# Streams in groups of four and four, and the second group's expert tiles laid between the opening steps of the rope attention

### What does this kernel compute?

```python
x = x + L0_attn_a_ref(layernorm(x), ...)      # 4 layers, 16 heads of 8, alibi, causal
x = x + L0_ffn_ref(layernorm(x), ...)         # experts
x = x + L0_attn_b_ref(layernorm(x), ...)      # rope attention, causal
x = x + L0_ffn_ref(layernorm(x), ...)         # experts
# the experts: B, N, D = 8, 512, 128; E, F = 8, 512
top_v, top_i = jax.lax.top_k(-dist, 2)        # dist to 8 centroids, hyperbolic
top_w = jax.nn.softmax(top_v, axis=-1)
comb = jnp.sum(jax.nn.one_hot(top_i, E) * top_w[..., None], axis=2)
h = jax.nn.gelu(jnp.einsum('bnd,edf->bnef', x, W1) + b1, approximate=False)
y = jnp.einsum('bnef,efd->bned', h, W2) + b2
out = jnp.einsum('bne,bned->bnd', comb, y)
```

### What was edited?

The groups become four and four (23 tiles each). `tiles_order` is written anew: the tail steps go at 2.0 a half beside the first group, and the rope jobs' opening steps at 2.1 a half beside the second one, from its ninth half on. The second group's tiles use other PSUM banks (bank 4 for the transposes, banks 5 and 7 for `up`), and the result of `down` has one bank in place of two. In round 0 one stream is combined beside the tiles, three during the opening steps, and four in the rope jobs; gathers are issued two at a time at places of their own. In round 1 the four streams of the first group are combined beside the tiles, and four after them. What the cut leaves out of the diff is the same choice of bank in ScalarE's lines, a wait of VectorE that asks for four combined streams in place of eight, and the old place of a load that now stands in `finish`.

```diff
@@ -61,7 +61,7 @@
 BP_N = 6 * D
 MP_C, MP_WP, MP_BP, MP_B1, MP_N = 0, 8, 136, 137, 137 + 32
 
-STREAMS = (6, 2)
+STREAMS = (4, 4)
 GROUPS = len(STREAMS)
 TILE = 256
 CAPS = tuple(n * T for n in STREAMS)
@@ -73,8 +73,8 @@
 DEEP = 6
 CLEAR = N_ALIBI * H * T // D
 CLEARS = -(-sum(GROWS) // CLEAR)
-TAIL_LEAD, TAIL_RATE = 4, 1.5
-HEAD_LAG = 13
+TAIL_LEAD, TAIL_RATE = 4, 2.0
+HEAD_LAG, HEAD_RATE = 8, 2.1
 
 
 def _plain(eng):
@@ -188,7 +188,8 @@
         bankA, bankB = bank[0:3], bank[3:5]
         bankPV, bankF, bankR = bank[5], bank[6], bank[7]
         mT_ps = bankF[:, 0:T // 2].bitcast(BF16)
-        bankX, bankH, bankY = bank[0], bank[1:3], bank[3:5]
+        bankY = bank[3]
+        bankX, bankH = [bank[0], bank[4]], [bank[1:3], [bankPV, bankR]]
         bankT = [bankF, bankR]
         bankG = [bankF, bankR, bankF, bankR]
 
@@ -353,23 +354,29 @@
                 encoder(n // CHUNKS, n % CHUNKS)
             tiles_order(0, lambda n: encoder(ENC + n // CHUNKS, n % CHUNKS), tile, finish,
                         lambda n: rope(-2 + n // CHUNKS, n % CHUNKS))
-            for n in range(-2 * CHUNKS + 2 * GTILES[1] - HEAD_LAG, JOBS * CHUNKS):
+            for n in range(JOBS * CHUNKS):
                 rope(n // CHUNKS, n % CHUNKS)
             tiles_order(1, lambda n: rope(JOBS + n // CHUNKS, n % CHUNKS), tile, finish, None)
 
         def tiles_order(round_, tail, tile, finish, head):
             p = 0
-            for h in range(2 * ETILES):
+            for h in range(2 * GTILES[0]):
                 while p < min(2 * CHUNKS, TAIL_LEAD + TAIL_RATE * h):
                     tail(p)
                     p += 1
                 tile(round_, h // 2, h % 2)
-                q = h - 2 * GTILES[0]
-                if q >= 0:
-                    finish(round_, q)
-                    if head and q >= HEAD_LAG:
-                        head(q - HEAD_LAG)
+            n = 0
+            for q in range(2 * GTILES[1]):
+                while head and n < HEAD_RATE * (q - HEAD_LAG):
+                    head(n)
+                    n += 1
+                finish(round_, q)
+                h = 2 * GTILES[0] + q
+                tile(round_, h // 2, h % 2)
             finish(round_, 2 * GTILES[1])
+            while head and n < 2 * CHUNKS:
+                head(n)
+                n += 1
 
         ROPE_EACH = 4
 
@@ -407,9 +414,19 @@
             return GROUPS * (S // JOBS) + (S % JOBS >= STREAMS[0])
 
         ROUTE = ENC - JOBS
-        COMBINE_FROM, COMBINE_EVERY = (HEAD_LAG - 2, 7), 6
-        COMBINE = {4: (-2, 25), 5: (-2, 35), 6: (-1, 10), 7: (-1, 20)}
-        COMBINE_BESIDE = 4
+        COMBINE_FROM, COMBINE_EVERY, COMBINE_BESIDE = (7, 4), (6, 5), (1, STREAMS[0])
+        COMBINE = {1: (-2, 27), 2: (-1, 8), 3: (-1, 28), 4: (0, 28), 5: (1, 28), 6: (2, 28), 7: (3, 28)}
+        GATHER = {1: (-2, 15), 2: (-2, 36), 3: (-1, 16), 4: (0, 20), 5: (1, 20), 6: (2, 20), 7: (3, 20)}
+
+        def gather_buffer(S):
+            return 0 if 4 <= S < JOBS else S % 2
+
+        def gathers(S):
+            return sum(gather_buffer(n) == gather_buffer(S) for n in range(S + 1))
+
+        def beside(i):
+
+            return i >= GTILES[0]
 
         @block.tensor
         def _(pe):
@@ -514,7 +531,7 @@
                         if j > 0:
                             pe.wait_ge(a_used, CHUNKS * (b + j))
                         elif rope_job:
-                            pe.wait_ge(ey_added, ETILES)
+                            pe.wait_ge(ey_added, GTILES[0])
                     elif j > 0 or c >= 3:
                         pe.wait_ge(a_used, CHUNKS * (b + j) + c - 2)
                     Q, K, bk = QS[j % 2], KS[j % 2], bankA[c % 3]
@@ -529,6 +546,8 @@
                     pair, k = divmod(c, CPP)
                     if c == 0:
                         pe.wait_ge(m_loaded, 48 * (b + j + 1))
+                        if j == 0 and rope_job:
+                            pe.wait_ge(ey_added, ETILES)
                     if j > 0 or c >= 2:
                         pe.wait_ge(exp_done, CHUNKS * (b + j) + c - 1)
                     Q, K, bk = QS[j % 2], KS[j % 2], bankB[c % 2]
@@ -677,26 +696,32 @@
                 if n >= 1:
                     pe.wait_ge(exT_ready, n)
                 for h in range(2):
-                    last = nc.tensor.transpose(bankX[:, h * P:(h + 1) * P], xrows[i % DEEP][:, h, :], ident[:])
+                    last = nc.tensor.transpose(bankX[beside(i)][:, h * P:(h + 1) * P], xrows[i % DEEP][:, h, :], ident[:])
                 last.then_inc(ex_ready, 1)
 
             def up(round_, i):
                 n = round_ * ETILES + i
                 pe.wait_ge(exT_ready, n + 1)
+                if i == GTILES[0]:
+                    jobs = ENC + round_ * JOBS
+                    pe.wait_ge(slots_ready, JOBS * (round_ + 1))
+                    pe.wait_ge(ot_done, QUADS * jobs)
+                    pe.wait_ge(x_added, 2 * jobs - 1)
+                    pe.wait_ge(f_added, 2 * ENC - 1)
                 for ft in range(FT):
                     if n >= 1 and ft % 2 == 0:
                         pe.wait_ge(egelu_done, FT * (n - 1) + ft + 2)
-                    mm(bankH[ft // 2][:, (ft % 2) * TILE:(ft % 2 + 1) * TILE], W1[i % DEEP][:, ft * P:(ft + 1) * P],
+                    mm(bankH[beside(i)][ft // 2][:, (ft % 2) * TILE:(ft % 2 + 1) * TILE], W1[i % DEEP][:, ft * P:(ft + 1) * P],
                        xcols[n % 2], start=True, stop=True).then_inc(eh_ready, 1)
 
             def down(round_, i):
                 n = round_ * ETILES + i
                 pe.wait_ge(egelu_done, FT * (n + 1))
-                if n >= 2:
-                    pe.wait_ge(ey_added, n - 1)
+                if n >= 1:
+                    pe.wait_ge(ey_added, n)
                 for h in range(2):
                     for ft in range(FT):
-                        last = mm(bankY[n % 2][:, h * D:(h + 1) * D], hT[n % 2][:, ft, h * P:(h + 1) * P],
+                        last = mm(bankY[:, h * D:(h + 1) * D], hT[n % 2][:, ft, h * P:(h + 1) * P],
                                   W2[i % DEEP][:, ft, :], start=(ft == 0), stop=(ft == FT - 1))
                 last.then_inc(ey_ready, 1)
 
...
@@ -1070,11 +1095,11 @@
             def combine(S):
 
                 M = S % JOBS
-                dve.wait_ge(y_gathered[S % 2], 16 * 2 * TT * (S // 2 + 1))
+                dve.wait_ge(y_gathered[gather_buffer(S)], 16 * 2 * TT * gathers(S))
                 for k in range(2):
                     for t in range(TT):
                         row = xs[:, M * TT + t, :]
-                        last = v.scalar_tensor_tensor(out=row, in0=yg[S % 2][:, k * TT + t, :],
+                        last = v.scalar_tensor_tensor(out=row, in0=yg[gather_buffer(S)][:, k * TT + t, :],
                                                       scalar=wts[:, M, k, t:t + 1], in1=row,
                                                       op0=ALU.mult, op1=ALU.add)
                     if k == 0:
@@ -1278,7 +1303,7 @@
                 dve.wait_ge(ey_ready, n + 1)
                 if n >= 3:
                     dve.wait_ge(y_stored[n % 3], 16 * (n // 3))
-                v.tensor_tensor(yrows[n % 3], bankY[n % 2][:, 0:2 * D].rearrange("p (h d) -> p h d", h=2),
+                v.tensor_tensor(yrows[n % 3], bankY[:, 0:2 * D].rearrange("p (h d) -> p h d", h=2),
                                 B2[i % DEEP].unsqueeze(1).broadcast_to([P, 2, D]), ALU.add).then_inc(ey_added, 1)
 
             def tile(round_, i, half_tile):
@@ -1288,13 +1313,13 @@
                     add_bias(round_, i)
 
             def finish(round_, q):
-                S, at = divmod(q - COMBINE_FROM[round_], COMBINE_EVERY)
-                if at == 0 and 0 <= S < COMBINE_BESIDE:
+                S, at = divmod(q - COMBINE_FROM[round_], COMBINE_EVERY[round_])
+                if at == 0 and 0 <= S < COMBINE_BESIDE[round_]:
                     combine(round_ * JOBS + S)
-                if round_ == 0 and q == HEAD_LAG - 1:
-                    rope_ln()
+                    if round_ == 0:
+                        rope_ln()
                 if round_ == 1 and q == 2 * GTILES[1]:
-                    for S in range(JOBS + COMBINE_BESIDE, 2 * JOBS):
+                    for S in range(JOBS + COMBINE_BESIDE[1], 2 * JOBS):
                         combine(S)
 
             v.memset(bankPV[:], 0.0).then_inc(pv_clear, 1)
@@ -1427,23 +1452,25 @@
                         out=x_rows, out_offset=bass.IndirectOffsetOnAxis(ap=slots[:, S % JOBS, c:c + 1], axis=0),
                         in_=xnR[:, S % 2, c % TT, :], in_offset=None).then_inc(x_scattered[S % 2], 16)
 
-            def gather(S):
-                m = S % JOBS
-                if first_of_group(S):
-                    for n in range(3):
-                        done = S // JOBS * ETILES + (GTILES[0] if m == 0 else ETILES)
-                        pool.wait_ge(y_stored[n], 16 * len(range(n, done, 3)))
-                if S >= 2:
```

(56 more changed lines are left out.)

### What did one profiled run look like?

How to read it: one execution, slowest core, us unless ns; L and a number is a source line. 1 busy time by engine, 2 the same in 40 slices (tenths; PEclk the granted TensorE clock), 3 DMA queues, 4 the chain that set the end, 5 groups by cost and what they waited for, 6 DMA issues and landing times.

```text
span 2827.1 us, 52345 instructions
## 1 busy us (share of the span) xinstructions
PE 2443.6 (86%) x19582; PEld 1515.2 (54%) x19582; DVE 1870.4 (66%) x5205; ACT 1549.6 (55%) x2646; POOL 907.8 (32%) x1037
## 2 busy tenths in 40 slices
PE   3799999999999999999988888879856988898994
PEld 1345455555555554554555554469743544554984
DVE  6877777677777777777777777433147787884312
ACT  0366766666666667667665555634412544455452
POOL 6233233233233332332333332223352123223116
PEclk9799999999999999999999999989977999998997
DMA  4252333233233233233222221056832212112775
GB/s 108 74 156 89 100 100 97 91 99 111 81 100 114 79 102 108 85 97 106 86 69 61 60 70 42 13 158 197 240 108 65 69 58 67 54 54 78 212 220 162
DMA packets 158013, 285.56 MB, mean 101 GB/s; under 512 B 22264, under 2 KB 111992, under 8 KB 156024
## 3 DMA queue, kind: packets, MB, share of 16 engines
q1 hardware_dynamic: 149376, 264.23, 30.9%
q0 software_dynamic: 8384, 17.97, 2.3%
HBM read 227.33 MB, written 95.96 MB: 114 GB/s over the span
## 4 chain that ended last, share of the span: by engine, by line
PE 52%; DVE 21%; ACT 10%; POOL 8%; issue 5%; DMA 2%; SPq 1%; POOLq 0%; DVEq 0%; ACTq 0%
PE bank L559 9%; DVE mx L1182 8%; PE bank L523 7%; PE bank L537 7%; PE bank L689 4%; PE bank L699 4%; PE bank L631 4%; PE bank L620 4%; ACT big L781 4%; PE bank L525 3%; POOL xnR L1444 2%; PE bank L579 2%; PE bank L489 2%; POOL fp_sb L1444 2%; POOL big L1467 1%
## 5 line engine op out<-in xcount | busy, mean ns | idle before, releaser
L1182 DVE TENSOR_REDUCE mx<-bank 128x4 f32<-128x512 f32 x1600 | 1050.5, 685 | 422.2 <-PE bank L525 416.9
L781 ACT ACTIVATE big<-bank,mshift 128x512 f32<-128x512 f32 x1040 | 686.8, 688 | 435.0 <-PE bank L537 429.4
L523 PE MATMUL bank<-KS,QS 96*128 96x512 bf16 (+3 forms) x2560 | 703.1, 315 | 130.8 <-DVE mx L1182 83.8
L537 PE MATMUL bank<-QS,KS 99*128 99x512 bf16 (+3 forms) x2560 | 626.4, 306 | 21.9 <-ACT big L781 9.1
L783 ACT ACTIVATE big<-bank 128x512 f32<-128x512 f32 x560 | 327.7, 599 | 389.3 <-PE bank L542 383.4
L1467 POOL TENSOR_SCALAR_AFFINE_SELECT big<-big 128x768 f32<-128x768 f32 (+1 forms) x416 | 265.2, 661 | 790.8 <-ACT big L781 790.8
L523 PEld LDWEIGHTS bank<-KS,QS 96*128 96x128 bf16 x2560 | 258.6, 101 | 464.7 <-DVE mx L1182 263.2
L525 PE MATMUL bank<-mask_a,ident_b 128*128 128x128 bf16 x2560 | 501.9, 227 | 0.0
L559 PE MATMUL bank<-big,V 128*9 128x512 f32 (+3 forms) x5120 | 431.7, 442 | 15.3 <-POOL big L1467 13.1
L537 PEld LDWEIGHTS bank<-QS,KS 99*128 99x128 bf16 x2560 | 214.1, 100 | 157.6 <-ACT big L781 49.4
L525 PEld LDWEIGHTS bank<-mask_a,ident_b 128*128 128x128 bf16 x2560 | 260.4, 102 | 56.2 <-issue 33.3
(11 more groups left out here) (217 smaller groups left out, 3061.6 us busy)
## 6 DMA issues: line engine op xcount, KB each, us to landing
big<-e_pack SPq DMA_DIRECT2D x92, 578.0 KB, 4.4
QS<-part_scr SPq DMA_DIRECT2D x480, 96.0 KB
KS<-part_scr SPq DMA_DIRECT2D x480, 96.0 KB
part_scr<-parts SPq DMA_DIRECT2D x80, 384.0 KB, 2.5
x_rows<-in_alibi SPq DMA_DIRECT2D x47, 384.0 KB, 4.9
y_rows<-in_alibi SPq DMA_DIRECT2D x47, 384.0 KB, 5.3
big<-x_rows SPq DMA_DIRECT2D x92, 128.0 KB, 2.3
y_rows<-big SPq DMA_DIRECT2D x92, 128.0 KB
```

Source lines behind the costliest of these rows:

```text
L523: mm(bk[:, col:col + w], Q[0:ROW_MAX, hh, t * P:(t + 1) * P], K[0:ROW_MAX, hh, 0:w], start=True, stop=False)
L537: last = mm(bk[:, col:col + w], K[0:ROWS, hh, t * P:(t + 1) * P], Q[0:ROWS, hh, t * P:T], start=(n == 0 or b + j < CLEARED), stop=(b + j < ...
L781: A(dst, src, ACT.Exp, bias=mshift[:]).then_inc(exp_done, 1)
L1182: v.tensor_reduce(dst, src, axis=AX.X, op=ALU.max).then_inc(a_used, 1)
```

### How long did it take before?

| | before |
|---|---|
| median of 3 runs, us | 2825.43 |
| lowest and highest, us | 2822.45, 2827.89 |
| the profiled execution's own time, us | 2828.83 |
| its span, us | 2827.1 |
| TensorE matmul (PE) busy | 2443.6 us, 86% |
| VectorE (DVE) busy | 1870.4 us, 66% |
| ScalarE (ACT) busy | 1549.6 us, 55% |
| GpSimd (POOL) busy | 907.8 us, 32% |
| chain that ended last | PE 52%, DVE 21%, ACT 10%, POOL 8%, issue 5% |

### What was expected?

TensorE was taken as full in the expert tiles but idle between round 0's tiles and the rope jobs' attention, a stretch to fill. 2825 - 49 - 6 + 17 + 6 + 5 = 2798 us, range 2774 to 2830.

### What happened to the run time?

Slower: a run takes 0.8% more time than it did.

The changed kernel takes 2849.53 us (median of 9 runs, 2843.03 to 2852.96) against 2825.82 us (median of 10): ratio 1.008, 95% interval 1.0069 to 1.0091. It is slower by 23.7 us, where 27 us less had been forecast. Its profiled execution took 2846.0 us and has a span of 2844.3 us.

A forecast was written before the change was run, and what follows sets the result against it.

The forecast's parts named there:

- Opening steps between the tiles: Round 0's second group: 78 of 80 rope-job opening steps laid between its 46 halves fill TensorE's idle time; gain 49 us.
- the earlier first tile: Start of round 0: the first tile no longer waits for the sixth stream's scatter; gain 6 us.
- The 20 us that the forecast left for in-order waits: Before the second pass: of some 69 us, 20 stay for first gather behind its store, projections' loads, second pass's start.
- Four combines in the rope jobs: Rope jobs: four combines move in, where VectorE is at 80%; cost 5 us.
- Round 1's earlier combine and the single bank for `down`: Round 1: first combine stands nearer its gather, and down waits for the bias of the tile before; cost 6 us.
- Four streams after the last tile in place of two: End: four streams depend on the last tile, GpSimd gathers take 10 us a stream, end at 2844; cost 17 us.
- The way in which it could end slower: Opening steps between tiles stall TensorE at GpSimd and DMA latencies, saving only 15 of 69 us: 2832 us; slower 0.15.

### Why was the prediction wrong?

The forecast was 2798 us, 27 us faster; measured were 2849.5, 24 us slower. The main cause is VectorE standing, in its fixed order, at combines whose gathers had not landed, in the rope jobs and in round 1: with these combines moved to later places and nothing else changed, the kernel took 2829.2 us, 20.3 of the 23.7 us less. Behind that stand the combines' own work in the rope jobs, a longer end, and a round 1 that is slower also where no combine waits. The opening steps that were laid between the tiles did save time, and all this cost more. The spans and stretches below are those of single profiled executions, whose difference is 17.2 us where the medians' is 23.7.

- **Opening steps between the tiles, and the earlier first tile: forecast -49 and -6 us.** In the profiles the rope jobs' second pass, in which a job recomputes its scores for ScalarE's exponentials, begins 43.8 us earlier (2119.3 against 2163.1 us). Of these, 10.6 are the first tile's earlier start and 33.2 the opening steps. The mechanism was right; the steps' term was 16 us too large and the first tile's 5 too small. The 20 us that the forecast left for in-order waits look too few: three waits of TensorE alone sum to 25.7 us. In the rows below it waits for the first rope job's layer norm (which follows the first combine), for that job's keys, and for a tile's weights. SyncE's wait stands after them: it stood at a load until a stream's rows were scattered, with the tiles' stores queued behind it.

```profile
PE bank L439 <- DVE xn L903: 13.7, 1, 13.7
PE bank L540 <- DMA KS<-part_scr: 6.8, 1, 6.8
PE bank L699 <- DMA big<-e_pack: 5.2, 1, 5.2
```

```profile
SPq L1662 <- DMA x_rows<-xnR,slots: 9.4, 1, 9.4
```

  No run takes these waits apart.

- **Four combines in the rope jobs: forecast +5 us, with VectorE there at 80%. This is the step that failed most.** The stretch from the first to the last second-pass matmul grew by 26.6 us (433.0 to 459.6). With the four combines eight steps later the kernel took 2838.0 us, 11.6 less, and the stretch 450.1: the wait for gathers in flight, 18.5 us on VectorE, was worth 9.5 us. The same move, made on the kernel in which round 1's combines already stood later (2837.0 us), gave 7.8 us of time and only 3.8 of stretch, so its price is known to a few us only. With the combines at the later steps and three quarters of their work taken out the kernel took 2828.0 us and the stretch 440.2: 9.9 us for 6.3 us of work, so VectorE's work was paid in full there although it is busy only 77% of the stretch in the kernel before. TensorE's waits for the row maxes, which VectorE makes, went the same way: 28.6 us, then 15.7, then 9.6, against 7.4 before the change. Without any gather or combine in the rope jobs the stretch was 438.4, so GpSimd's 40 us of gathers cost about 2 us at most, within the spread of the profiles. The last 5.4 us are not explained. The forecast's 5 us is about half of the four combines' 9.1 us of work, as if VectorE's idle time would take in the rest, and it has no term for a combine waiting for its gather.

- **Round 1's earlier combine and the single bank for `down`: forecast +6 us.** It was 20.6 (185.6 to 206.2). The gather can start only when the first group's last tile is stored, and takes 10 us to issue; VectorE reached the combine at once, stood 15.2 us, and TensorE stood 12.8 us for the bias behind it. With that combine five halves of a tile later (the others follow it at the same distances) the kernel took 2837.0 us, 12.6 less, and round 1 196.6 us. The cause was named in the forecast, and the term was under a third of what it measured. The single bank has a part of the 11.0 us that are left: a VectorE wait of 9.1 us cost TensorE 3.0 us with two banks (the kernel before) and one of 9.2 us cost 6.8 with one. Another part, some 4 us of TensorE's idle time, lies at the start of the round, where the attention's last steps were laid closer between the tiles, 2.0 a half in place of 1.5. The forecast has no term for that, and no run takes it apart.

- **Four streams after the last tile in place of two: forecast +17 us.** It was 14.2 in the profiles. With two of these streams left out the kernel took 2826.5 us, 23.0 less, and the stretch behind the last `up` matmul fell from 54.3 to 34.3 us. This step held.

- **The way in which it could end slower** was put down to the opening steps giving back only 15 us. The time did end slower, but by another way: those steps gave 33 us, and the first tile's earlier start 11 more.

Both positions moved together give 2829.2 us, 0.1% above the kernel before: the change then only trades the gain before the second pass for the rest. In the profiles that is 45.4 us gained, against 19.6 in the rope jobs, 12.4 in round 1 and 14.2 at the end.

The trace agrees with what the Trainium skill says under "Perfetto Trace Analysis", section "Tensor Engine Instruction (MATMUL, LD_WEIGHTS)": VectorE, ScalarE and GpSimd are strict FIFO engines. The bias at 2713.3 us had its input ready while VectorE stood 15.2 us at the combine ahead of it. The same page, section "Summary: the profiler window per engine type", says that the slice of a GpSimd DMA leaves out the data movement. This trace agrees: the last gather of a stream in the rope jobs shows as 0.95 us at 2281.0 us, and VectorE's combine, which waits for its landing, starts at 2285.5.

### What carries over to other kernels?

When a consumer is moved to a new place in an engine's fixed order, price two things: its own work, which was paid in full here, where TensorE waits for that engine in turn, although it was busy only 77% of the time; and the time from the producer's last possible start to its landing, against the work that the order puts between the two. Look at what stands right behind the consumer, since that is what the wait holds up, and at how many buffers lie between it and the busiest engine. When groups of streams are made even, count what can only start after the last tile, here 10 us for every stream. Take such a price from more than one pair of profiles: the same move of the combines took 9.5 us off the rope jobs' stretch in one and 3.8 in the other.

### What did the runs show of the hardware?

A wait of VectorE was not worth its length: 18.5 us of waits taken away gave 9.5 us in the stretch in one pair of profiles, and 16.5 us gave 3.8 in another, while 6.3 us of work taken away gave 9.9. Eight gathers of 128 rows take GpSimd 10 us to issue (0.94 us each and 0.30 us between them), and leaving 32 of them out of the rope jobs gave about 2 us at most. A stop of TensorE cost more than its length: after 12.8 us the granted clock of the 20 us around it was 0.66 and the next `down` took 3.76 us in place of 1.95. The shorter stops cost nearly as much on top (1.6 and 1.8 us): after 6.8 us the next `down` took 3.59 us, and after 3.0 us (the kernel before) the next `down` and the next `up` took 2.81 us each in place of 1.95 and 1.89.
